# Continuous-filter graph layer: distances loaded for two pairs per transfer, the node layer's ln merged into the fifth pair's

## What was changed

The tiles of the node layer's exp and ln become 128 further columns behind the 2048 edge columns of buffer 0 of `soft` and `h`. In the fifth pair (buffer 0) the branch that runs has one ln over 2176 columns, and `hd_done` is raised by an increment of its own on ScalarE instead of by the small ln; the last node layer, after all batches, keeps its own ln. The distances of two pairs, which lie side by side in DRAM, are loaded by one transfer for each half of the partitions, issued at every even pair; a semaphore stands for two pairs. At the start, the first two pairs are still loaded singly. In the branch that does not run, clamp and softplus move to an earlier place in VectorE's order.

```diff
-        soft_d = sb("soft_d", [P, N])
-        hd = sb("hd", [P, N])
...
-        soft = sb("soft", [P, 2, CHUNKS * HALF])
-        h = sb("h", [P, 2, CHUNKS, HALF])
+        soft = sb("soft", [P, 2, EDGES + N])
+        h = sb("h", [P, 2, EDGES + N])
...
+        soft_d, hd = soft[:, 0, EDGES:], h[:, 0, EDGES:]
...
-        dist_in = [sem(f"dist_in_{k}") for k in range(D_RING)]
+        dist_first = sem("dist_first")
+        dist_in = [sem(f"dist_in_{k}") for k in range(D_RING // 2)]
...
-            load_dist(0, 2)
-            load_dist(0, 3)
+            load_dist_of_two(2)
...
-            def load_dist(b, p):
-
-                t = 2 * (p % 2)
+            def load_dist_of_two(b, p):
+
                 for u in range(2):
-                    act.dma_start(dist_wide[u * M:(u + 1) * M, p % D_RING, :, :],
-                                  distances[b, p // 2, u, t:t + 2, :].partition_broadcast(M)).then_inc(dist_in[p % D_RING], 16)
+                    act.dma_start(dist_wide[u * M:(u + 1) * M, p:p + 2, :, :].rearrange("m p t e -> m (p t e)"),
+                                  distances[b, p // 2, u, :, :].rearrange("t e -> (t e)").partition_broadcast(M)
+                                  ).then_inc(dist_in[p // 2], 16)
...
             def squares_of_two(b, p):
 
-                d = p % D_RING
                 act.wait_ge(gauss_done, by_two(b, p) - 1)
-                act.wait_ge(dist_in[d], loads_of(b, p, 2, D_RING))
-                act.wait_ge(dist_in[d + 1], loads_of(b, p + 1, 2, D_RING))
+                act.wait_ge(dist_in[p // 2], 32 * (b + 1))
...
-            def ln_z(g, buf, safe_z):
+            def ln_z(g, buf, safe_z, with_hidden):
 
                 act.wait_ge(filt_ready, FILT_CREDIT - CHUNKS + CHUNKS * g)
                 if safe_z:
                     act.wait_ge(z_taken, g + 1)
-                    nc.scalar.activation(h[:, buf, :, :].rearrange("p c e -> p (c e)"), soft[:, buf, :], ACT.Ln, bias=0.5,
+                    width = EDGES
+                    if with_hidden is not None:
+                        act.wait_ge(soft_d_exp, with_hidden)
+                        width = EDGES + N
+                    nc.scalar.activation(h[:, buf, 0:width], soft[:, buf, 0:width], ACT.Ln, bias=0.5,
                                          scale=0.5).then_inc(h_done, 1)
...
-                    ln_z(g, p % 2, safe_z)
-                    if follows(p + 10):
+                    ln_z(g, p % 2, safe_z, b + 1 if p == STEP_LN else None)
+                    if p % 2 == 0 and follows(p + 10):
 
                         act.wait_ge(sq_done, by_two(b, p + 2))
-                        load_dist(b + (p + 10) // PAIRS, (p + 10) % PAIRS)
+                        load_dist_of_two(b + (p + 10) // PAIRS, (p + 10) % PAIRS)
...
                     if p == STEP_LN:
-                        ln_hidden(b + 1)
+                        if safe_z:
+
+                            act.sem_inc(hd_done, 1)
+                        else:
+                            ln_hidden(b + 1)
...
             def second_loads():
                 squares_of_two(0, 2)
-                for p in range(4, D_RING + 2):
-
-                    if p >= D_RING:
-                        act.wait_ge(sq_done, p - D_RING + 1)
-                    load_dist(p // PAIRS, p % PAIRS)
+                load_dist_of_two(0, 4)
+                load_dist_of_two(0, 6)
+
+                act.wait_ge(sq_done, 2)
+                load_dist_of_two(1, 0)
```

More of the change, by code:

```diff
@@ L15 @@
 CHUNKS = 4
+EDGES = CHUNKS * HALF
 RING = 4
@@ L173, in slots_before, with squares_to @@
             return FIRST_SLOTS + SLOTS * b
-        def loads_of(b, p, copies, ring):
-            return 16 * copies * ((PAIRS // ring) * b + p // ring + 1)
+        def squares_to(b, p):
+            return 16 * ((PAIRS // RING) * b + p // RING + 1)
         def by_two(b, p):
@@ L190, in load, with load_dist, load_dist_of_two @@
                 sp.dma_start(adj_sb[:, buf, :], flat).then_inc(batch_in[buf], 16)
-            def load_dist(b, p):
-                t = 2 * (p % 2)
+            def load_dist(p, landed):
                 for u in range(2):
                     sp.dma_start(dist_wide[u * M:(u + 1) * M, p, :, :],
-                                 distances[b, p // 2, u, t:t + 2, :].partition_broadcast(M)).then_inc(dist_in[p], 16)
+                                 distances[0, 0, u, 2 * p:2 * p + 2, :].partition_broadcast(M)).then_inc(landed, 16)
+            def load_dist_of_two(p):
+                for u in range(2):
+                    sp.dma_start(dist_wide[u * M:(u + 1) * M, p:p + 2, :, :].rearrange("m p t e -> m (p t e)"),
+                                 distances[0, p // 2, u, :, :].rearrange("t e -> (t e)").partition_broadcast(M)
+                                 ).then_inc(dist_in[p // 2], 16)
             def store_squares(b):
@@ L229, in _ @@
             sp.sem_inc(out_written, OUT_CREDIT)
-            load_dist(0, 0)
+            load_dist(0, dist_first)
             load(0, 0)
             sp.dma_start(weights_sb[:, :], weights).then_inc(weights_in, 16)
-            load_dist(0, 1)
+            load_dist(1, dist_in[0])
             load(1, 1)
             store_squares(0)
-            load_dist(0, 2)
-            load_dist(0, 3)
+            load_dist_of_two(2)
             sp.wait_ge(squares_stored, STORES)
@@ L287, in factors @@
                 p = n // 2
-                pool.wait_ge(sq_in[p % RING], loads_of(b, p, 1, RING))
+                pool.wait_ge(sq_in[p % RING], squares_to(b, p))
                 pool.wait_ge(filt_taken, TAKEN_CREDIT - 2 * (R_RING - 1) + 2 * t)
@@ L331, in _ @@
             nc.vector.memset(x_bd2[:, 1, :], 0.0).then_inc(cleared, 1)
-            nc.vector.memset(hd[:, :], 0.0).then_inc(cleared, 1)
+            nc.vector.memset(hd, 0.0).then_inc(cleared, 1)
             nc.vector.memset(power_col[:, :], -0.5).then_inc(cleared, 1)
@@ L398, in clamp @@
                 dve.wait_ge(exp_done, g + 1)
-                nc.vector.tensor_scalar(soft[:, buf, :], soft[:, buf, :], EXP_CEILING, None, ALU.min).then_inc(clamp_done, 1)
+                nc.vector.tensor_scalar(soft[:, buf, 0:EDGES], soft[:, buf, 0:EDGES], EXP_CEILING, None, ALU.min).then_inc(clamp_done, 1)
             def softplus(g, buf):
                 dve.wait_ge(ln_done, g + 1)
-                nc.vector.scalar_tensor_tensor(out=h[:, buf, :, :].rearrange("p c e -> p (c e)"), in0=z_all,
-                                               scalar=b1_shift[:, 0:1], in1=soft[:, buf, :],
+                nc.vector.scalar_tensor_tensor(out=h[:, buf, 0:EDGES], in0=z_all,
+                                               scalar=b1_shift[:, 0:1], in1=soft[:, buf, 0:EDGES],
                                                op0=ALU.add, op1=ALU.max).then_inc(h_done, 1)
@@ L415, in batch @@
                         add_up(b, odd, p - 1, 3)
+                    if not safe_z and (not last or p + 1 < PAIRS):
+                        clamp(b * PAIRS + p + 1, (p + 1) % 2)
+                        softplus(b * PAIRS + p + 1, (p + 1) % 2)
                     if norm_now:
@@ L426, in batch @@
                         norm_var(b + 2)
[L427 to L430, removed]
                     chunk(b, p, 3)
@@ L491, in _, with first_square @@
         def _(act):
-            def load_dist(b, p):
-                t = 2 * (p % 2)
+            def load_dist_of_two(b, p):
                 for u in range(2):
-                    act.dma_start(dist_wide[u * M:(u + 1) * M, p % D_RING, :, :],
-                                  distances[b, p // 2, u, t:t + 2, :].partition_broadcast(M)).then_inc(dist_in[p % D_RING], 16)
-            def first_square(p):
-                act.wait_ge(dist_in[p], loads_of(0, p, 2, D_RING))
+                    act.dma_start(dist_wide[u * M:(u + 1) * M, p:p + 2, :, :].rearrange("m p t e -> m (p t e)"),
+                                  distances[b, p // 2, u, :, :].rearrange("t e -> (t e)").partition_broadcast(M)
+                                  ).then_inc(dist_in[p // 2], 16)
+            def first_square(p, landed):
+                act.wait_ge(landed, 32)
                 nc.scalar.activation(sq[:, p, :, :], dist_wide[:, p, :, :], ACT.Square,
@@ L508, in squares_of_two @@
             def squares_of_two(b, p):
-                d = p % D_RING
                 act.wait_ge(gauss_done, by_two(b, p) - 1)
-                act.wait_ge(dist_in[d], loads_of(b, p, 2, D_RING))
-                act.wait_ge(dist_in[d + 1], loads_of(b, p + 1, 2, D_RING))
-                nc.scalar.activation(sq[:, :, :, :], dist_wide[:, d:d + 2, :, :], ACT.Square,
+                act.wait_ge(dist_in[p // 2], 32 * (b + 1))
+                nc.scalar.activation(sq[:, :, :, :], dist_wide[:, p:p + 2, :, :], ACT.Square,
                                      bias=offs_col[:, 0:1]).then_inc(sq_done, 1)
@@ L524, in exp_z @@
                 act.wait_ge(z_ready, 2 * g + 2)
-                nc.scalar.activation(soft[:, buf, :], z_all, ACT.Exp,
```

(19 more changed lines are left out.)

## The program it belongs to

```python
def ssp(x): return softplus(x) - LN2
# x, adj: (64, 128, 128); e = A = adj; r = relu(layernorm(x))
g  = exp(coeff * (e[..., None] - offsets)**2)            # (b, i, j, 64)
h  = ssp(einsum('bijg,fg->bijf', g, W1) + b1)            # (b, i, j, 128)
Wf = (einsum('bijf,gf->bijg', h, W2) + b2) * A[..., None]
rf = einsum('bjd,fd->bjf', r, Wa)
y  = einsum('bjf,bijf->bif', rf, Wf * A[..., None])      # sum over neighbours j
y  = ssp(y @ Wd1.T + bd1) @ Wd2.T + bd2                  # the node layer
out = x + y
```

## Where the time went without the edit

| | |
|---|---|
| median of 3 runs | 2912.71 us (2903.95 to 2931.81) |
| profiled execution, its own time and its span | 2921.78 us, 2919.7 us |
| mean granted TensorE clock | 0.994 |
| busy ACT | 2849.2 us, 98% |
| busy PE | 2865.9 us, 98% (ends modelled) |
| busy DVE | 2705.0 us, 93% |
| busy POOL | 2517.1 us, 86% |
| DMA | 192677 packets, 822.99 MB, 282 GB/s |
| distance loads | 1016 issues by ACT and 8 by SyncE, 256 KB each, 8.8 us to landing on ACT's queue |
| squares' loads | 512 issues, 1024 KB each, 15.5 us to landing |

### Its profile

One profiled execution on the slowest core, in us unless ns is written; L12 is line 12 of the kernel. 1 busy time (PEld: TensorE's weight loads), 2 busy tenths in 40 slices (PEclk: granted clock), 3 DMA queues, 4 the chain that ended last, 5 costly groups with the idle time before them and its releaser, 6 DMA issues.

```text
span 2919.7 us, 56288 instructions
## 1 busy us (share of the span) xinstructions
PE 2865.9 (98%) x12873; PEld 1819.4 (62%) x12873; DVE 2705.0 (93%) x4624; ACT 2849.2 (98%) x1669; POOL 2517.1 (86%) x1348
## 2 busy tenths in 40 slices
PE   6999999999999999999999999999999999999998
PEld 3655666656666666666666666666666666666665
DVE  4988999989999999999999999999899999999998
ACT  7999999999999999999999999999999999999997
POOL 5878898888898898988888988989889889889887
PEclk8999999999999999999999999999999999999999
DMA  9999999999999999999999999999999999999993
GB/s 256 273 280 269 283 286 288 289 272 296 294 283 293 289 285 287 287 293 282 279 297 289 289 283 290 299 286 289 273 279 292 294 289 290 288 278 298 289 282 139
DMA packets 192677, 822.99 MB, mean 282 GB/s; under 512 B 28688, under 2 KB 61456, under 8 KB 127120
## 3 DMA queue, kind: packets, MB, share of 16 engines
q1 hardware_dynamic: 111376, 556.35, 61.4%
q10 hardware_dynamic: 81280, 266.40, 36.1%
HBM read 814.25 MB, written 8.39 MB: 282 GB/s over the span
## 4 chain that ended last, share of the span: by engine, by line
PE 39%; DMA 32%; POOL 15%; SPq 7%; issue 6%; DVE 1%; POOLq 0%; DVEq 0%; ACT 0%
DMA sq_wide<-squares 27%; PE filt_ps L622 16%; POOL factor L290 13%; PE z_ps L612 12%; PE filt_ps L616 10%; SPq L206 6%; DMA squares<-adj_sq 5%; DVE product L385 1%; POOL rstd L274 0%; POOL x_bd L263 0%; SPq L209 0%; PE filt_ps L630 0%; POOL xc L275 0%; POOL adj_sq L269 0%; DVE yt L393 0%
## 5 line engine op out<-in xcount | busy, mean ns | idle before, releaser
L290 POOL TENSOR_TENSOR factor<-sq_wide,rft 128x1024 f32<-128x1024 f32 x1024 | 2399.4, 2367 | 378.4 <-DMA sq_wide<-squares 313.6
L622 PE MATMUL filt_ps<-h,weights_sb 64*128 64x512 f32 x4096 | 1934.6, 602 | 0.1
L616 PE MATMUL filt_ps<-h,weights_sb 64*128 64x512 f32 x4096 | 1885.1, 595 | 30.1 <-DVE product L385 17.2
L385 DVE SCALAR_TENSOR_TENSOR product<-filt_ps,b_col,factor 128x512 f32<-128x512 f32 x2048 | 1521.0, 743 | 185.0 <-PE filt_ps L622 114.0
L393 DVE TENSOR_REDUCE yt<-product 128x4 f32<-128x512 f32 x2048 | 1382.5, 678 | 1.5 <-issue 1.5
L616 PEld LDWEIGHTS filt_ps<-h,weights_sb 64*128 64x128 f32 x4096 | 746.1, 187 | 572.8 <-issue 408.3
L612 PE MATMUL z_ps<-gauss,weights_sb 64*128 64x512 f32 x4096 | 1095.3, 600 | 1.9 <-ACT soft L525 1.9
L525 ACT ACTIVATE soft<-z_ps,weights_sb 128x2048 f32<-128x2048 f32 x512 | 1028.7, 2009 | 22.5 <-PE z_ps L612 22.0
L533 ACT ACTIVATE h<-soft 128x2048 f32<-128x2048 f32 x512 | 1000.1, 1953 | 9.6 <-PE filt_ps L622 9.6
L612 PEld LDWEIGHTS z_ps<-gauss,weights_sb 64*128 64x128 f32 x4096 | 559.2, 187 | 287.6 <-issue 77.6
L622 PEld LDWEIGHTS filt_ps<-h,weights_sb 64*128 64x128 f32 x4096 | 642.3, 185 | 116.7 <-PE filt_ps L616 0.9
(11 more groups left out here) (40 smaller groups left out, 338.6 us busy)
## 6 DMA issues: line engine op xcount, KB each, us to landing
sq_wide<-squares SPq DMA_DIRECT2D x512, 1024.0 KB, 15.5
dist_wide<-distances ACTq DMA_DIRECT2D x1016, 256.0 KB, 8.8
squares<-adj_sq SPq DMA_DIRECT2D x512, 8.0 KB
x_sb<-x_t SPq DMA_DIRECT2D x64, 64.0 KB, 9.3
adj_sb<-distances SPq DMA_DIRECT2D x64, 64.0 KB, 16.7
out_t<-out_sb SPq DMA_DIRECT2D x64, 64.0 KB, 16.5
dist_wide<-distances SPq DMA_DIRECT2D x8, 256.0 KB, 4.9
weights_sb<-weights SPq DMA_DIRECT2D x1, 545.5 KB, 6.1
```

Of the source, the lines that this page charges most:

```text
L290: nc.gpsimd.tensor_tensor(factor[:, n % R_RING, :, :].rearrange("p u (c j) -> p u c j", c=GROUPS), sq_wide[:, p % RING, :, n % 2, :].rearr ...
L385: nc.vector.scalar_tensor_tensor(out=product[:, c, :], in0=filt_ps[:, c, :], scalar=b2_col[:, 0:1], in1=factor[:, n % R_RING, c % 2, :], o ...
L616: return nc.tensor.matmul(filt_ps[:, c, :], w2_sb[0:M, :], h[0:M, buf, c, :], start=True, stop=False).then_inc(half_done, 1)
L622: return nc.tensor.matmul(filt_ps[:, c, :], w2_sb[M:P, :], h[M:P, buf, c, :], start=False, stop=True).then_inc(filt_ready, 1)
```

## A guess before measuring

The prediction took ScalarE to bound the kernel and summed 2913 us, less 6 for the joint ln, less 5 for better DMA, to 2902 us, range 2882 to 2925.

## Measured

Run time went up by 5.4%.

| | before | after |
|---|---|---|
| median of the runs compared | 2917.85 us (2903.95 to 2931.81) | 3073.04 us (3061.79 to 3095.79) |
| ratio, 95% interval | | 1.0542, 1.0457 to 1.0626: slower |
| profiled execution: its time, its span | 2921.78, 2919.7 us | 3065.22, 3063.4 us |
| ScalarE busy, idle in the span | 2849.2, 70.5 us | 2857.4, 206.0 us |
| DMA mean | 282 GB/s | 269 GB/s |

The squares are the squared adjacency, which SyncE's queue loads for GpSimd. The idle is the span less the busy time. The span grew by 143.7 us, ScalarE's idle time by 135.5 us, its busy time by 8.2 us: it waits more.

The account below looks back on a forecast made before the run.

Parts of the forecast that it names:

- ScalarE bounds the kernel before: Whole run: ScalarE busy 2849.2 of 2919.7 us, its listed waits between 50 and 2860 us only 29 us.
- The joint ln saves 0.09 us a batch: Fifth pair's ln on ScalarE: separate ln's 0.20 us replaced by 0.11 for 128 more columns; about 6 us over 64 batches.
- The increment of the semaphore by ScalarE: Smaller other side, in place of the small ln: a gap up to 0.15 us a batch, only cancelling the gain.
- If the wider rows reach the second rate: Distance loads: cost falling from 0.136 to the squares queue's 0.110% per MB would free some 6% of DMA time.
- The named other side: Both pairs' loads together delay squares; one in four of 256 bursts costing ScalarE 1 us gives 2977 us; no separate chance.
- 5 us back from a better DMA: Part of ScalarE's 29 us of waits, descending from GpSimd's 314 us wait for squares through VectorE and TensorE: 5 us regained.

Follow-up runs that it names:

- the unswapped order: Changed kernel with each distance load split into two with 4 KB rows, same 1 MB burst, halves lower, lower, upper, upper: 3033.43 us, ratio 1.0353 against the kernel before.

## Review

### Why the prediction was wrong

The forecast was 2902 us and a change within 1%; the kernel took 3073.04 us against 2917.85, a ratio of 1.0542 (1.0457 to 1.0626), far outside the range of 2882 to 2925.

**Main cause, shown.** The two-pair load brings 512 KB in a row to the lower 64 partitions and then 512 KB to the upper 64, where the kernel before alternated halves every 256 KB. With only this put into the kernel (beside the harmless joint ln), with rows of 4 KB and 512 KB at every pair as before, it took 3092.48 us, a ratio of 1.0562. With the burst of 1 MB kept and only the halves taken by turns, by swapping two loops, it took 2904.61 us against 2932.10, a ratio of 0.9918, where the unswapped order gave 1.0353.

**Step by step.**

- ScalarE bounds the kernel before: right. It is busy 2849.2 of 2919.7 us, and after the change its idle time grew by 135.5 of the 143.7 us of the span.
- The joint ln saves 0.09 us a batch, 6 us in all: right. In the pair that was compared it saved 0.10: the next exp starts 1.90 us behind the joint ln, where it started 2.00 us behind the pair's ln before. With the joint ln alone ScalarE's busy time fell by 5.7 us and the ratio was 0.9984 (0.9937 to 1.0032).
- The increment of the semaphore by ScalarE might open a gap of up to 0.15 us: it opened none in the timeline, as these 1.90 us show.
- "If the wider rows reach the second rate, some 6% of the DMA time goes": this is the step that failed (the two rates give 6.7 of the 97.5%). The distance queue took 0.136% of the span per MB and the squares' queue 0.110, and I put the difference down to the row, 4 KB against 8. But the two loads differ also in their partitions: 64 against 128. With 8 KB rows the distance queue took 1176 us of the engines' span for the same bytes, not less than its 1054 us. And 8 KB rows in the schedule of before, 32 partitions a load, left the queue at 1047 us and gave a ratio of 1.0113 (1.0072 to 1.0155), not a gain.
- What is left to explain both numbers is the number of partitions; no run loaded distances to all 128, so this is inferred. While only distances move, the busy engines reach 221 GB/s in the trace before, while only squares move, 375 (worked out from the packets in stretches of 0.5 us). A load to half the partitions moves at about 0.6 of the rate and keeps the engines' share near 1. The Trainium skill, SBUF — State Buffer, "Door 1: the DMA port swizzle", says that partitions 0 to 63 reach only 8 of the 16 ports through which DMA writes, as many as 0 to 31. By that page a 64-partition load is limited to about 218 GB/s; the 221 GB/s of the trace before and the 214 of the changed kernel agree, the 241 of the kernel with runs to one half alone lies a tenth above it, and no row here names a port.
- The forecast had no term for the order of the halves, and that carried the loss. With 256 KB by turns, the tail of one half's load can overlap with the head of the other's; with 512 KB in a row less can. That reading of the overlap is inferred; what the traces show is the rate while both queues move data: 278 GB/s before, 246 with the change, 261 with the runs to one half alone, and 257 with the burst of 4 KB rows, which the swap of the two loops raised to 273.
- The named other side, "both pairs' loads now go out together, twice the bytes in one burst, and delay the squares", 2977 us (it is added to 2913 without the 6 us of the joint ln): right that the squares' wait would carry the loss (313.6 to 462.4 us on GpSimd), wrong in its cause and too small. The same burst with halves by turns was faster than before, and GpSimd's wait for squares fell to 116.1 us.
- I priced 5 us back from a better DMA, and did not ask what a worse one would cost. GpSimd's wait for squares grew by 148.8 us, and most of it in one place: ahead of the seventh pair of each batch, from 191 us in all to 302 (worked out from the starts on GpSimd and the landings). That pair's load is issued right behind the eight stores of the next batch's squares; in the changed kernel one such load left 5.9 us after its slot was free and took another 20.2 to land. With the stores issued a pair earlier the changed kernel took 2975.49 us (2913.07 to 2980.06) instead of 3073.04, and the largest wait moved with them, to the sixth pair (173 us). SyncE's own wait for the stores to land fell from 456.2 to 169.0 us, but the load that follows it is seldom the one that GpSimd waits for: 18 us in all in the changed kernel. How much the kernel before would gain by early stores was not tried.

Part of the 5.4% is left without a clean share: wide rows cost 1.1% alone, but put onto runs to one half they add nothing that can be told (1.0533 against 1.0562), and on top of the burst and the runs they go with 1.0542 against 1.0353. The terms do not add, and why is open.

### What to carry to other kernels

When loads cover only half of the partitions, the order of the halves belongs to the tuning: let them go by turns in short pieces (256 KB here), and do not merge transfers in a way that lengthens the run to one half, even if it halves the number of issues. Before putting a difference in cost per byte between two queues down to one property of their transfers, list what else differs, partitions above all. And where the DMA engines have a share near 1, price a few per cent of their rate by the tightest load, here the one issued right behind the stores in its queue, not by the slack of the transfer that is changed.

### What the runs showed of the hardware

- The DMA share says nothing of the rate: stretches of the changed kernel with a share of 1.03 and of 1.00 moved 213 and 385 GB/s.
- A load's landing is that of the last of its sixteen semaphore increments, and this one comes late: over the 512 loads of squares the last came 4.5 us behind the fifteenth on average in the kernel before, and 4.9 after the change, of 15.5 and 15.6 us from issue to landing. Why one lags so far is open.
- Two loads to different halves, issued close together from one queue, do help each other here: swapping the loops brought the median landing of the 256 KB loads to 6.9 us, against 8.6 unswapped, and that of the squares to 12.5, against 14.9. The Trainium skill, SBUF — State Buffer, "Can I just issue two DMAs to hit both halves?", puts the gain of two concurrent loads, one to each half, at only 6% and says that they serialize. While only distances move the traces agree: 237 GB/s with halves by turns against 221 unswapped, 7% more. But in this kernel, with a third stream to all partitions beside them, the order of the halves decided between ratios of 1.0353 and 0.9918, and between 257 and 273 GB/s while both queues move.
- A burst of 1 MB of data that are needed only pairs later was, with halves by turns, no worse than an even supply and probably better (0.9918 against 0.9984 for the joint ln alone, whose intervals just overlap).
- In a stall of the changed kernel TensorE was busy for 1.67 of 3 us, and in the next stretch, 1581 to 1584 us, its granted clock averaged 0.80, part of it at 1.2 instead of 2.4 GHz; over the whole run the mean granted clock was 0.980, and 0.994 in the kernel before.
